# Decoder kernel: the six local layers' output product, norm and feed-forward in two token halves, with the next layer's first projections beside the second half

## The diff under test

The output product of tokens 0 to 511 (Y, four steps of two head pairs) goes into the queue among the units of the last two tiles, and so do that half's residual, shift and norm. The second half's output product (Z) follows the last unit. The feed-forward takes each half for itself; a half of each result is kept in one PSUM bank. The norm's inverse root is taken by ScalarE as Ln and Exp, where it was Sqrt and then VectorE's reciprocal. The tables of turns have new numbers, and the steps of the next layer that come before an edge (k, q, v and x of its tile 0 on TensorE) are issued at the end of the loop's body, interleaved with the second half. The loops run five times; the last layer stands behind them, and the first layer's early steps stand ahead.

```diff
+                 "s_ps", "max_done", "exp_done", "inv_done", "p_done", "o_ps", "o_free", "y_ps", "x_done", "mid_done",
+                 "mean_ps", "dev_done", "dev_sq_done", "var_ps", "log_var_done", "rstd_done", "spread_ps", "gain_done",
+                 "xn_done", "h_ps", "gate_done", "h_done", "y2_ps")
...
-        norm = Norm(s, "ln", xs[:, WIN:WIN + T], xn, g, sc[:].rearrange("p a b -> p (a b)"),
-                    S["xs_done"], 2)
+        dev = s.sb("dev", [P, T])
+        dev_sq = s.sb("dev_sq", [P, T])
+        rstd = s.sb("rstd", [P, NTOK])
...
-        a_ps = lambda c: pr[:] if c % 2 == 0 else whole(tr[:])
-        gate_ps = lambda c: whole(out_ps[:]) if c % 2 == 0 else whole(sc[:])
-        gates = (gate, gate_2)
+        half = lambda h: slice(h * BANK, (h + 1) * BANK)
+        up_ps = lambda c: (out_ps, sc, tr)[c]
+        gates = (gate[:, half(0)], gate[:, half(1)], gate_2[:, half(0)])
...
+        pe_turns = {"k": -1.372, "q": -1.057, "v": -0.765, "x": -0.482, "Tk0": -0.458, "Tk1": -0.374, "Tq0":
+                    -0.331, "Tq1": -0.268, "S": -0.069, "Tp": 0.485, "Te": 0.659, "W": 0.817}
+        pe_once = {"Y": (6.568, 6.631, 6.801, 7.035,), "Z": (8.569,), "mean": (7.465, 8.874,), "var": (7.877,
+                   8.96,), "spread": (8.079, 9.008,), "up": (8.602, 8.891, 8.962, 9.125, 9.249, 9.459,), "down":
+                   (9.054, 9.796,)}
...
+        act_once = {"dev_square": (7.681, 8.685,), "rstd": (8.048, 8.964,), "gelu": (8.981, 8.996, 9.133, 9.219,
+                    9.423, 9.489,)}
...
+        dve_once = {"mid": (6.99, 8.159,), "shift_mid": (7.282, 8.268,), "dev": (7.478, 8.366,), "gain": (8.148,
+                    8.809,), "gate": (8.398, 8.638, 8.724, 9.231, 9.561, 9.574,), "out": (8.86, 10.189,),
+                    "shift_x": (8.886, 10.261,)}
...
+        pool_once = {"tables": (8.585,)}
+        PERIOD, EDGE = 10.6, -0.338
...
+            return sorted(steps + [(at, kind, n) for kind, ats in once.items() for n, at in enumerate(ats)])
+
+        def split(steps):
+
+            edge = min([EDGE] + [at for at, kind, _ in steps if kind[0] in "TSWC" or kind in ("root", "exp")])
+            early, own = [x for x in steps if x[0] < edge], [x for x in steps if x[0] >= edge]
+            both = sorted([(at, kind, n, 0) for at, kind, n in own] + [(at + PERIOD, kind, n, 1) for at, kind, n in early])
+            return ([(kind, n) for _, kind, n in early], [(kind, n) for _, kind, n in own],
+                    [(kind, n, later) for _, kind, n, later in both])
...
+                    if kind == "k" and t % (NTOK // 2) == 0:
+                        pe.wait_ge(S["xs_done"], i * 2 + (1 + t // (NTOK // 2)))
...
+                def attended(h, pairs):
+
+                    for c in pairs:
+                        last = pe.matmul(pr[:, 0:BANK], w_o[:, c, :], att[:, c, half(h)], start=(c == 0),
+                                         stop=(c == NP - 1))
+                    if NP - 1 in pairs:
+                        last.then_inc(S["y_ps"], 1)
+
+                def normed(kind, h):
+
+                    tiles = range(h * NTOK // 2, (h + 1) * NTOK // 2)
+                    if kind == "mean":
+                        pe.wait_ge(S["mid_done"], i * 2 + (h + 1))
+                        if h:
+                            pe.wait_ge(S["xn_done"], i * 2 + h)
+                        last = pe.matmul(pr[:, half(1)], g.mean_mat[:], xs[:, WIN + h * BANK:WIN + (h + 1) * BANK],
+                                         start=True, stop=True)
+                        last.then_inc(S["mean_ps"], 1)
+                    elif kind == "var":
+                        pe.wait_ge(S["dev_sq_done"], i * 2 + (h + 1))
+                        for m, t in enumerate(tiles):
+                            last = pe.matmul(pr[:, BANK + m:BANK + m + 1], dev_sq[:, t * P:(t + 1) * P],
+                                             g.mean_mat[:, 0:1], start=True, stop=True, skip_group_check=True)
+                        last.then_inc(S["var_ps"], 1)
+                    else:
+                        pe.wait_ge(S["rstd_done"], i * 2 + (h + 1))
+                        for m, t in enumerate(tiles):
+                            last = pe.matmul(pr[:, BANK + m * P:BANK + (m + 1) * P],
+                                             rstd[:, t:t + 1].to_broadcast([P, P]), g.ident[:],
+                                             start=True, stop=True, skip_group_check=True)
+                        last.then_inc(S["spread_ps"], 1)
+
+                def up(n):
+
+                    h, c = divmod(n, NH)
+                    lo, m = HCH[c]
+                    pe.wait_ge(S["xn_done"], i * 2 + (h + 1))
+                    if h:
+                        pe.wait_ge(S["h_done"], i * (2 * NH) + (c + 1))
+                    elif c == 0:
+                        pe.wait_ge(loaded["w_1"], i * 16 + 16)
+                        pe.wait_ge(S["o_free"], i * UNITS + UNITS)
+                    elif c == 1:
+                        pe.wait_ge(S["sub_done"], i * UNITS + UNITS)
+                    else:
+                        pe.wait_ge(S["tr_free"], i * (TR * NTOK) + TR * NTOK)
+                    for b, off in enumerate((lo, HID + lo)):
+                        last = pe.matmul(up_ps(c)[0:m, b, :], w_1[:, off:off + m], xn[:, half(h)], start=True, stop=True)
+                    last.then_inc(S["h_ps"], 1)
+
+                def down(h):
+
+                    pe.wait_ge(S["h_done"], i * (2 * NH) + (h + 1) * NH)
+                    pe.wait_ge(S["mid_done"], i * 2 + 2)
+                    pe.wait_ge(loaded["w_2"], i * 16 + 16)
+                    to = out_ps[:, 0, :] if h else pr[:, half(0)]
+                    for c, (lo, m) in enumerate(HCH):
+                        last = pe.matmul(to, w_2[0:m, c, :], att[0:m, c, half(h)], start=(c == 0), stop=(c == NH - 1))
+                    last.then_inc(S["y2_ps"], 1)
...
+                    if kind == "Y":
+                        if n == 0:
+                            pe.wait_ge(loaded["w_o"], i * 16 + 16)
+                            pe.wait_ge(S["v_done"], i * (2 * NTOK) + 2 * NTOK)
+                            pe.wait_ge(S["o_free"], i * UNITS + UNITS // 2)
+                        attended(0, range(2 * n, 2 * n + 2))
+                    elif kind == "Z":
+                        pe.wait_ge(S["o_free"], i * UNITS + UNITS)
+                        pe.wait_ge(S["mid_done"], i * 2 + 1)
+                        attended(1, range(NP))
...
-                for h in range(2):
-                    for c in range(NP):
-                        last = pe.matmul(pr[:, h * BANK:(h + 1) * BANK], w_o[:, c, :],
-                                         att[:, c, h * BANK:(h + 1) * BANK], start=(c == 0), stop=(c == NP - 1))
-                last.then_inc(S["y_ps"], 1)
-                norm.tensor(pe, i, 2)
-                pe.wait_ge(loaded["w_1"], i * 16 + 16)
-                pe.wait_ge(loaded["w_2"], i * 16 + 16)
-                pe.wait_ge(norm.done, i + 1)
-                for c, (lo, m) in enumerate(HCH):
-                    if c >= 2:
-                        pe.wait_ge(S["h_done"], i * NH + (c - 1))
-                    for b, (to, off) in enumerate(((a_ps(c), lo), (gate_ps(c), HID + lo))):
-                        for h in range(2):
-                            last = pe.matmul(to[0:m, h * BANK:(h + 1) * BANK], w_1[:, off:off + m],
-                                             xn[:, h * BANK:(h + 1) * BANK], start=True, stop=True)
-                    last.then_inc(S["h_ps"], 1)
-                pe.wait_ge(S["h_done"], i * NH + NH)
...
+            opening = steps(0)
+            for kind, n in pe_early:
+                opening(kind, n)
+            with pe.Fori(0, L - 1) as i:
+                here, ahead = steps(i), steps(i + 1)
+                for kind, n, later in pe_body:
+                    (ahead if later else here)(kind, n)
+            last_layer = steps(L - 1)
+            for kind, n in pe_own:
+                last_layer(kind, n)
...
+                def inverse_root(h):
+
+                    act.wait_ge(S["var_ps"], i * 2 + (h + 1))
+                    mine = rstd[:, h * NTOK // 2:(h + 1) * NTOK // 2]
+                    act.activation(mine, pr[:, BANK:BANK + NTOK // 2], ACT.Ln, bias=g.eps[:, 0:1])\
+                       .then_inc(S["log_var_done"], 1)
+                    act.wait_ge(S["log_var_done"], i * 2 + (h + 1))
+                    act.activation(mine, mine, ACT.Exp, scale=-0.5).then_inc(S["rstd_done"], 1)
+
+                def gelu(n):
+
+                    h, c = divmod(n, NH)
+                    m = HCH[c][1]
+                    act.wait_ge(loaded["vec"], i * 16 + 16)
+                    act.wait_ge(S["h_ps"], i * (2 * NH) + (n + 1))
+                    if h:
+                        act.wait_ge(S["h_done"], i * (2 * NH) + (c + 1))
+                    act.activation(gates[c][0:m], up_ps(c)[0:m, 1, :], ACT.Gelu, bias=vec[0:m, 3 + c:4 + c])\
```

(157 more changed lines are left out.)

46 lines of the change are left out of this document (16 added, 30 removed).

## What the kernel has to compute

```python
def attn_layer(x, Wqkv, qs, ksc, Wo):
    q, k, v = heads(split(x @ Wqkv, 3))
    q = l2norm(q) * qs
    k = l2norm(k) * ksc
    q = q * cos * scale + rotate_half(q) * sin * scale
    k = k * cos * inv + rotate_half(k) * sin * inv
    out = local_attention(q, k, v)      # softmax over own and previous window of 32
    return out @ Wo

def ffn_layer(x, g, bln, W1, b1, W2, b2):
    mu = x.mean(-1); var = ((x - mu) ** 2).mean(-1)
    xn = (x - mu) / jnp.sqrt(var + 1e-05) * g + bln
    a, gate = jnp.split(xn @ W1 + b1, 2, -1)
    return a * jax.nn.gelu(gate, approximate=False) @ W2 + b2

for i in range(6):                      # shift_tokens: half the features of the token before
    x = x + attn_layer(shift_tokens(x), Wqkv[i], q_scale[i], k_scale[i], Wo[i])
    x = x + ffn_layer(shift_tokens(x), ln_g[i], ln_b[i], W1[i], b1[i], W2[i], b2[i])
```

## The kernel as it stood

| | before |
|---|---|
| time, median of 3 | 4986.93 us |
| the profiled execution's own time | 4972.2 us |
| its span | 4969.2 us |
| PE busy | 4394.1 us (88%) |
| DVE busy | 2792.0 us (56%) |
| ACT busy | 2428.7 us (49%) |
| POOL busy | 2824.6 us (57%) |
| mean granted clock | 0.907 |

### Profiler output for the unedited kernel

The page is one execution under the profiler, slowest core; times in us unless marked ns, Lnnn a source line. Parts: engine busy times, 40 slices in busy tenths (PEclk is TensorE's granted clock), DMA queues, the critical chain, the costliest instruction groups (busy, mean ns, idle before and its releaser), DMA issues. The chain is left out here.

```text
span 4969.2 us, 68924 instructions
## 1 busy us (share of the span) xinstructions
PE 4394.1 (88%) x21823; PEld 2186.4 (44%) x21823; DVE 2792.0 (56%) x3379; ACT 2428.7 (49%) x4352; POOL 2824.6 (57%) x1598
## 2 busy tenths in 40 slices
PE   6988697979797979689879999999999999999973
PEld 2333253535353535333344544445454544445431
DVE  3756483838383939356565555555555555555505
ACT  1444473737373727214545555555555555555530
POOL 0000283828282828000028888888889888888880
PEclk6778898989898989758889999999999999999995
DMA  0000000000000000000010000000000000000000
GB/s 18 3 3 0 35 1 24 1 23 1 23 1 23 1 22 1 4 8 1 1 32 2 2 3 3 3 3 3 3 2 4 2 3 3 3 3 1 1 0 9
DMA packets 18021, 34.92 MB, mean 7 GB/s; under 512 B 3418, under 2 KB 12250, under 8 KB 16746
## 3 DMA queue, kind: packets, MB, share of 16 engines
q1 hardware_dynamic: 17642, 30.22, 1.9%
HBM read 29.69 MB, written 0.52 MB: 6 GB/s over the span
## 5 line engine op out<-in xcount | busy, mean ns | idle before, releaser
L1190 POOL TENSOR_TENSOR xat_p_sum<-xat_p_sum,xat_p_full 128x1024 f32<-128x1024 f32 x768 | 1836.1, 2391 | 227.4 <-ACT xat_p_full L1140 189.5
L1231 DVE TENSOR_REDUCE xat_part<-xat_ring 128x2 f32<-128x1024 f32 (+1 forms) x815 | 934.1, 1182 | 552.1 <-PE xat_ring L1009 549.3
L1140 ACT ACTIVATE xat_p_full<-xat_sc 128x512 f32<-128x512 f32 (+1 forms) x1632 | 870.4, 594 | 726.9 <-PE xat_sc L1049 692.7
L1035 PE MATMUL xat_acc<-xat_p_full,xat_v 128*64 128x512 f32 (+1 forms) x3264 | 792.0, 605 | 0.0
L1048 PE MATMUL xat_sc<-xat_q_hh,xat_k_hl 128*128 128x512 f32 (+1 forms) x1632 | 775.6, 475 | 15.3 <-ACT xat_p_full L1140 14.0
L1049 PE MATMUL xat_sc<-xat_q_lm,xat_k_h 128*128 128x512 f32 (+1 forms) x1632 | 645.3, 395 | 0.0
L1734 POOL TENSOR_TENSOR loc_sind<-loc_qk,loc_tab 128x512 f32<-128x512 f32 x192 | 239.5, 1268 | 459.5 <-DVE loc_squares L1795 386.2
L1048 PEld LDWEIGHTS xat_sc<-xat_q_hh,xat_k_hl 128*128 128x128 f32 (+1 forms) x1632 | 302.8, 186 | 301.2 <-issue 155.3
L1502 PE MATMUL loc_pr<-loc_w_qkv,loc_xs 128*128 128x512 f32 x576 | 310.0, 665 | 116.2 <-DVE loc_cosd L1789 73.3
L1745 POOL TENSOR_TENSOR loc_weights_n<-loc_probs,loc_rinv 128x512 f32<-128x512 f32 (+1 forms) x384 | 309.3, 826 | 102.3 <-DVE loc_rinv L1823 67.6
L1035 PEld LDWEIGHTS xat_acc<-xat_p_full,xat_v 128*64 128x64 f32 (+1 forms) x3264 | 197.1, 136 | 368.5 <-issue 289.8
(11 more groups left out here) (408 smaller groups left out, 7052.7 us busy)
## 6 DMA issues: line engine op xcount, KB each, us to landing
loc_w_qkv<-in_L_ffn_w SPq DMA_DIRECT2D x6, 1536.0 KB, 6.5
loc_w_o<-in_L_ffn_wo SPq DMA_DIRECT2D x6, 512.0 KB, 3.4
xat_ctxT<-in_ctxT SPq DMA_DIRECT2D x12, 256.0 KB, 2.7
xat_w_qk<-in_L_xattn_wqk SPq DMA_DIRECT2D x16, 128.0 KB, 2.0
loc_w<-in_L_ffn_w SPq DMA_DIRECT2D x6, 341.0 KB, 3.0
loc_w<-in_L_ffn_w SPq DMA_DIRECT2D x6, 192.0 KB, 2.3
loc_rope<-in_rope SPq DMA_DIRECT2D x1, 1024.0 KB
xat_w_o<-in_L_xattn_wo SPq DMA_DIRECT2D x16, 64.0 KB, 1.8
```

The costliest lines, as they stand in the source:

```text
L1035: last = pe.matmul(acc[h * GROUP:(h + 1) * GROUP, :], v[0:size, t, e * GROUP:(e + 1) * GROUP], p_full[0:size, (e * NT + t) % RING, cols(h) ...
L1140: act.activation(p_full[0:size, at_.buffer(t), cols(h)], sc[0:size, n % 3, :], ACT.Exp, scale=GROUP ** -0.5).then_inc(S["exp_done"], 1)
L1190: pool.tensor_tensor(p_sum[:, e, :], first_in, p_full[:, at_.buffer(t), :], ALU.add)\
L1231: ins = dve.tensor_reduce(part[:, 2 * t:2 * t + 2, c], slot[:, :, 0:chunks[c][1]], AX.X, ALU.max)
```

## Measured

Run time went down by 4.0%.

The changed kernel takes 4783.8 us, the median of four runs (4782.64 to 4795.27); the kernel before takes 4983.06 us on the same count. The ratio is 0.9602, with an interval of 0.9576 to 0.9628: 4% faster, and inside the forecast range. The two profiled executions have spans of 4969.2 and 4782.5 us, 186.7 apart.

A forecast was written before the change was run, and what follows sets the result against it. The prediction took the 86.8 us serial chain between local layers as the bound; five passages at net 33 us (165) plus 24 in the last layer save 189 us, giving 4798 us, between 4755 and 4845.

The forecast's parts named there:

- The half chain: Between layers, output product to shift at half width: some 31 us for 61.1; first half through about 22 us after last unit.
- The filling: Start of the next layer, from its first product to its first scores: 25.7 us, taken as unchanged.
- The inserted work: Last attention tiles: 7.9 us of output product and about 4.5 of norm products enter; attention ends some 6 us later.
- The last layer: Tail of the sixth local layer, which has no successor: 61.1 - 31 - 6 = 24 us won.
- The sum: Whole local stage: 165 us from the five passages between layers plus 24 from the final layer, 189 us won.
- five junctions: Passages from layer to layer: 39 us won less some 6 in the attention, net 33 each, times five 165.
- The way to slower: In-order queues: inserted steps delay score and softmax rounds, costing 42 us a layer against 39 won; about 5010 us; slower 0.02.

## Review

### Why the prediction was right, and where a step was off

**The main cause.** A layer fell from 245.74 to 211.42 us because 86.8 us between the last output product and the next layer's first scores became 47.3. That stretch had been one serial chain over all 1024 tokens, with TensorE waiting inside it. Three parts share the 34.3 us. With the first half put behind the attention and the next layer behind this one, so that the halves overlap only each other, a layer takes 231.50 us: 14.2 from the halving. With the first half back beside the attention (the next layer still behind) it takes 222.26, with the early next layer back (the first half still behind) 221.34: about 10 us each, and they add up to 20.1 when both are on. The higher clock is inside these parts and no fourth one. Over the whole passage it was 0.80 before, 0.84 to 0.88 with both steps undone, 0.83 to 0.88 with only the next layer behind, 0.90 to 0.95 with only the first half behind, and 0.96 in the changed kernel; how many microseconds of each part it gives was not separated.

**The half chain.** The prediction took some 31 us from the last output product to the end of the second half, and 22 to the next layer's first product. The 22 us, on which the next layer hangs, were right: 21.7. The 31 were too short between layers. The output product took 7.1 us, from there to the second half's up product it was 12.7 in place of 9, and to the end of its down product 12.0 in place of 11.5: 31.8 us before any residual. With residual and shift, among the next layer's projections, it was 39.5. The next layer's first scores did not wait for that, as its first tile needs the first half only. In the last layer, where nothing is interleaved, the half chain took 30.4 us to the end of its residual.

**The filling.** It was taken as 25.7 us, unchanged, and was 25.6. This was right by two terms that the prediction did not see and that cancel. The k, q and v products took 1.98 + 1.96 + 1.96 = 5.9 us in place of 3.78 + 3.64 + 3.50 = 10.9, at the higher clock. Against it, 3.5 us without work stand in TensorE's queue where the loop now turns, between the projections and the transposes, and the rest went, as it seems, to steps of the second half that share the queues. The last passage, with no turn in it, is 3 us shorter than the others. In the kernel before with only unused products added to keep TensorE busy, whose loop turns ahead of the filling, the filling took 22.4 us.

**The inserted work.** The prediction let the attention end 6 us later, for some 12 us of products put into its last tiles. It ended 5.1 us later in the layer shown and 6.1 on average. The inserted steps alone make the last three tiles 5.3 us longer (48.89 us, against 43.60 with the same turns and no insertion). The size was right, though both of its terms came out smaller. At the idle share that the prediction read, 3.07 of 20 us, the last three tiles (43.9 us) would hold 6.7 idle us, which takes 12.4 us of products down to about 6. Over the attention shown TensorE was busy only 7.9 us more (155.61 against 147.73), at a clock of 1.00 in place of 0.98, and its idle time fell by only 2.8 us (11.2 to 8.4); the difference is the 5.1. The new turns, which the prediction left out, made each middle tile 0.5 us longer; with the kernel before and these turns alone, four of five layers took as long as before.

**The clock.** This is the term that was missing. The granted clock between two layers was 0.76 to 0.88 and became 1.00 and 0.93; the second half's output product took 7.13 us against 15.83 / 2 = 7.9. In the kernel before, unused products put where TensorE waits, which remove no step from the chain, made a passage 10.4 us shorter and a layer 6.5 us, as they cost part of it in the attention. The Trainium skill (TensorE: Matmul & The Clock Gate, Part 1: The HAM clock gate (the "warmup" mystery)) says that the gate follows "how busy the PE has been recently"; the trace agrees: where those products occupied TensorE between two layers the clock was 0.94 to 1.00, and where the next layer's first products stood alone, behind the whole of the layer before, 14.63 us of work in 27.89, it was 0.69.

**The last layer.** 24 us were forecast: 61.1 less 31, less the attention's 6. From its output product to the end of the last residual it took 56.7 us before and 30.4 after, 26.3 less, and its attention was 6.4 longer (165.2 against 158.8): 20 us in all. The 61.1 us were too much, for they hold the loop's turn and the next layer's shift, which the last layer has not.

**The sum.** The five passages took 202.0 us less (39.5 to 40.1 in each of the first four, and 42.8 in the last, which has no loop's turn), the last tail 26.3 less, and the six attentions 36.5 more: 191.8. The stage shows 191.7, and 189 was predicted. In the prediction's terms five junctions gave 171.6 and not 165, and the last layer 20 and not 24; the two misses partly cancel. The medians are 199.3 apart and the profiled spans 186.7. The profiled execution of the kernel before, 4972.2 us, was 11 us under its median and that of the changed kernel 1 over; where in the program such differences lie is not shown, but the stages ahead of the local one moved by up to 19 us between executions with the same code.

**The way to slower.** It was that inserted steps would hold up the units of the last tiles and of the next layer's start by 42 us a layer. They held the attention up by 5 to 7 us a layer; the early next layer gained about 10.

### What to carry to other kernels

Where a phase ends in a serial chain over the whole width, cut the chain in two and put the first half's part beside the busy phase ahead of it and the second half's part under the start of the next phase: each of the three steps (halving, moving ahead, starting the next early) was worth 9 to 14 us of a layer's 246 here, and the last two added up. Size such a change by two stretches read off the timeline, from the last output to the next input and from there to full work, and add a term for the clock, for products that stood alone at a lower one come back faster when the queue is kept full. Use the period of the repeated part to compare versions, not the total, when untouched stages vary by more than the part in question.

### What the runs showed of the hardware that was not expected

**A queue kept occupied is worth time even if its work is useless.** Thirty-two extra products a layer in the kernel before made it 6.5 us a layer faster and the program 0.8% (0.5 to 1.1%), with TensorE busy for 51.49 of the 54.63 us between two layers.

**The turn of a loop cost about 3 us on both engines on which it lay in the chain.** In the kernel before VectorE stood 3.18 us by "issue" between the last residual and the shift, on the path:

```profile
1092.32 0.68 DVE L1773 COPY loc_xs<-all_xT 64x1024 f32<-64x1024 f32 x1 [3.18 <-issue]
```

In the changed kernel TensorE shows it between the projections and the transposes of tile 0, whose first operand VectorE had finished at 1047.6:

```profile
1046.06 1.52 DVE L1940 TENSOR_TENSOR loc_cosd<-loc_cosd,loc_ss 128x1024 f32<-128x1024 f32 x1 [0.94 <-ACT loc_ss L1730]
...
1048.21 0.64 PE L1541 MATMUL loc_pr<-loc_w_qkv,loc_xs 128*32 128x256 f32 x8 [1.11 <-ACT loc_v L1738]
...
1052.36 1.97 PE L1512 MATMUL loc_tr<-all_ident,loc_cosd 128*128 128x128 f32 x8 [3.52 <-issue]
```

Into the last layer, which stands behind the loop, the same instructions follow each other at once:

```profile
1686.04 0.64 PE L1541 MATMUL loc_pr<-loc_w_qkv,loc_xs 128*32 128x256 f32 x8 [1.11 <-ACT loc_v L1738]
1686.61 1.09 PE L1512 MATMUL loc_tr<-all_ident,loc_cosd 128*128 128x128 f32 x8
```

The idle time is 2.9 to 3.5 us in each of the four passages with a turn and none in the fifth, which is 3 us shorter from output product to first scores (44.0 against 47.0). A version without the loop was not run.

**A table load delays little more than its own time.** Between the norm's Exp and the first GELU:

```profile
1025.08 0.21 ACT L1775 ACTIVATE loc_rstd<-loc_rstd 128x4 f32<-128x4 f32 x1
1025.30 1.28 ACT L1785 ACT_TABLE_LOAD   x1
...
1026.60 0.69 ACT L1785 ACTIVATE loc_gate<-loc_out_ps,loc_vec 128x512 f32<-128x512 f32 x1
```

From the end of one function at 1025.29 to the start of the next are 1.31 us, 1.28 of them the load.
